# The bias matmuls of two scan layers with 2 rows of operands in place of 128

## The chip, the cores and the metric

The kernel runs on one NeuronCore of one Trainium2 chip. A run's time is the device time of that core in microseconds. The kernel before was timed three times: 2099.6, 2098.84 and 2095.87 us, median 2098.84 us. A lower time is better.

## The reference

Four layers stand in a residual chain over x, of shape (2, 2048, 512), with one conditioning vector per batch row. Two of them are scans over 2048 steps, and they are what this case is about; what is computed, cut to that:

```python
# layer 1 ("rnn"): h0 = the conditioning vector
xw = einsum('ntd,dh->nth', x, Wx) + b
h  = tanh(xw_t + h @ Wh)                    # 2048 steps; x = x + h

# layer 3 ("leaky"): W = [Wh | Wz], leak = 1 - alpha
gate = sigmoid(h @ Wh.T + z_t @ Wz.T + b)
h    = tanh(h * leak + gate * z_t)          # 2048 steps; x = x + h
```

Layer 0 is a gated wavelet step which the kernel folds into a factor on x, and layer 2 is a mixture of experts with two shared experts and a top-2 choice among eight.

## The kernel before

**Order of the stages.** `build` runs `scan_layer` for layer 1 (names `rnn_...`), then `shared_part` 0, `routed_part` and `shared_part` 1 for layer 2, then `scan_layer` again for layer 3 (names `leaky_...`). Each is a block of five instruction streams (SP, POOL, PE, ACT, DVE), written by hand, whose order is the order of the code; semaphores join them.

**How a scan is tiled.** The 2048 steps of the 2 batch rows are cut into 32 segments that run side by side, so that one step works on 64 lanes, and a segment has 64 steps. A warm-up of 24 steps (rnn) or 56 steps (leaky) gives each segment its starting state, the first half of it "rough" (with the high halves of the operands alone). Then comes a round of 64 steps that writes results. Steps go in chunks of 4; one accumulator in PSUM of 128 partitions by 4 blocks by 256 columns holds a chunk. With its warm-up the rnn runs 22 chunks and the leaky layer 30.

**What TensorE does in a step.** `state` (matmuls of line 280, 64 columns each) adds the product of the hidden state with the recurrent weights: 16 in a rough step, 48 in a full one. Then `bulk` prepares a quarter of the next chunk's accumulator: 4 or 12 matmuls of line 264 (256 columns, operands in fp32r), and last one matmul of line 266, which adds the bias. ScalarE and VectorE turn the accumulator into the next hidden state meanwhile, and split the next chunk's x into a high and a low part (lines 364 and 433). In the first step of a chunk `bulk` waits for the last low part (line 433, `x_ready`).

**The bias.** The bias row is scaled and split into a high and a low part in fp16. `b2` (printed as `rnn_b` and `b`) has the high part in partition 0 and the low part in partition 1. In the kernel before it has 128 partitions, of which 126 hold zero: POOL writes zeros into all of them (lines 208 and 1437), DVE waits for that (`b_zeroed`) before it writes row 0, and a DMA brings the low part to row 1. `ones16`, which POOL fills on line 209, is the moving operand, with 2^10 everywhere. So line 266 is a matmul of 128 rows by 128 columns with 256 moving columns, of which 2 rows contribute.

Of the kernel before, what the change touches and what calls it, by code (L numbers as in the profile page):

```python
# [11 lines left out]
F16 = mybir.dt.float16  # L12
I32 = mybir.dt.int32

P = 128
BATCH, TIME, D = 2, 2048, 512
KD = D // P
# [5 lines left out]
CW = CHUNK_STEPS * LANES  # L23
# [16 lines left out]
def scan_layer(nc, name, src, x_in, x_out, cond, ident, ones, warm, rough, leaky, parts, gate=None, ready=None):  # L40
# [11 lines left out]
    with ExitStack() as ctx:  # L52
        sb = lambda n, s, d=F32: ctx.enter_context(nc.sbuf_tensor(f"{name}_{n}", s, d))
        sems = []

        def sem(n):
            sems.append(nc.alloc_semaphore(name=f"{name}_{n}"))
            return sems[-1]
# [3 lines left out]
        if gate:  # L62
            xs = sb("xs", [P, CHUNKS, KD, CW])
            x_hi = [sb(f"x_hi{i}", [P, KD, CW], F32R) for i in range(2)]
            x_lo = [sb(f"x_lo{i}", [P, KD, CW], F32R) for i in range(2)]
            hist = [sb(f"hist{i}", [P, KD, CW]) for i in range(2)]
            xo = [gate["xres"][:, i] for i in range(2)]
            wraw = sb("wraw", [P, 2, KD, D])
            wr_hi, wr_lo = sb("wr_hi", [P, KD, D], F16), sb("wr_lo", [P, KD, D], F16)
            wx_hi, wx_lo = sb("wx_hi", [P, KD, D], F32R), sb("wx_lo", [P, KD, D], F32R)  # L70
            brow, bs = sb("brow", [1, D]), sb("bs", [1, D])
            b_lo, b2 = sb("b_lo", [1, D], F16), sb("b2", [P, D], F16)
            scale, inv_scale = sb("scale", [P, 1]), sb("inv_scale", [P, 1])
        else:
            xs, x_hi, x_lo, hist, xo = (ready[n] for n in ("xs", "x_hi", "x_lo", "hist", "xo"))
            wr_hi, wr_lo, wx_hi, wx_lo, b2, inv_scale, decay = (ready[n] for n in ("wr_hi", "wr_lo", "wx_hi", "wx_lo", "b2", "inv_scale", "decay"))
        ones16 = sb("ones16", [P, CW], F16)
        mx = sb("mx", [P, 4])
# [26 lines left out]
        wr_in, wx_in, b_in = sem("wr_in"), sem("wx_in"), sem("b_in")  # L105
        x_loaded = [sem(f"x_loaded{i}") for i in range(CHUNKS // 2)] if gate else ready["x_loaded"]
        b_zeroed = sem("b_zeroed")
        zeroed, w_chain, w_mm = sem("zeroed"), sem("w_chain"), sem("w_mm")
        wr_hi_ready, wx_hi_ready, wr_ready, wx_ready = sem("wr_hi_ready"), sem("wx_hi_ready"), sem("wr_ready"), sem("wx_ready")
        b_lo_ready, b_ready, h0_ready = sem("b_lo_ready"), sem("b_ready"), sem("h0_ready")  # L110
# [45 lines left out]
        with nc.Block() as block:  # L156
# [48 lines left out]
            @block.gpsimd  # L205
            def _(pool):
                if gate:
                    nc.gpsimd.memset(b2[:], 0.0).then_inc(b_zeroed, 1)
                nc.gpsimd.memset(ones16[:], 2.0 ** 10).then_inc(zeroed, 1)  # L209
                nc.gpsimd.memset(h_hi[:], 0.0).then_inc(zeroed, 1)  # L210
                nc.gpsimd.memset(h_lo[:], 0.0).then_inc(zeroed, 1)
                if leaky:
                    nc.gpsimd.memset(hd[:], 0.0).then_inc(zeroed, 1)
                else:
                    pool.wait_ge(b_lo_ready, 1)
                    pool.dma_start(b2[1:2, :], b_lo[:]).then_inc(b_ready, 16)
# [192 lines left out]
            def _(dve):  # L409
# [62 lines left out]
                if gate:  # L472
# [13 lines left out]
                    dve.wait_ge(b_in, 16)  # L486
                    dve.wait_ge(b_zeroed, 1)
                    link(nc.vector.tensor_scalar(bs[:], brow[:], scale[0:1, 0:1], 2.0 ** -10, ALU.mult, ALU.mult))
# [179 lines left out]
def shared_part(nc, src, part, keep, x_in, x_out, dram):  # L668
# [15 lines left out]
    with ExitStack() as ctx:  # L684
        sb = lambda n, s, d=F32: ctx.enter_context(nc.sbuf_tensor(f"sh{part}_{n}", s, d))
        sem = lambda n: ctx.enter_context(nc.semaphore(f"sh{part}_{n}"))
# [62 lines left out]
        else:  # L749
# [6 lines left out]
            wr_raw, wx_raw = (stage[q % 2][:].rearrange("p (k n) -> p k n", k=KD) for q in (LOADED, LOADED + 1))  # L756
            b_in, b_zeroed, wr_hi_ready, wx_hi_ready, b_lo_ready, split_done = (sem(n) for n in ("b_in", "b_zeroed", "wr_hi_ready", "wx_hi_ready", "b_lo_ready", "split_done"))

# [45 lines left out]
        with nc.Block() as block:  # L804
# [323 lines left out]
            def _(dve):  # L1128
# [195 lines left out]
                def scan_scale(step):  # L1324
# [7 lines left out]
                    elif step == 2:  # L1332
# [6 lines left out]
                        link(nc.vector.tensor_scalar(brow[:], brow[:], lk_scale[0:1, 0:1], 2.0 ** -10, ALU.mult, ALU.mult))  # L1339
                        dve.wait_ge(b_zeroed, 1)  # L1340
                        link(nc.vector.tensor_copy(b2[0:1, :], brow[:]))
# [71 lines left out]
            def _(pool):  # L1413
# [22 lines left out]
                else:  # L1436
                    nc.gpsimd.memset(b2[:], 0.0).then_inc(b_zeroed, 1)
                    for number in range(8 * PART_GROUPS):
# [149 lines left out]
def build(nc, src, out, x2, x3, dram):  # L1588
    with ExitStack() as ctx:
# [11 lines left out]
        sem = lambda n: ctx.enter_context(nc.semaphore(n))  # L1601
# [5 lines left out]
                "ids": sm("ids", [P, TILES], I32), "token_of": sm("token_of", [P, SLOT_TILES], I32), "owner": sm("owner", [1, SLOT_TILES], I32),  # L1607
                "brow": sm("brow", [1, D]), "b_lo": sm("b_lo", [1, D], F16), "b2": sm("b2", [P, D], F16), "decay": sm("decay", [P, KD]),
                "lk_scale": sm("lk_scale", [P, 1]), "lk_inv": sm("lk_inv", [P, 1]), "lk_mx": sm("lk_mx", [P, 4]),
# [86 lines left out]
```

## Time and profile before

| | |
|---|---|
| median of three runs | 2098.84 us |
| the profiled execution | 2099.6 us, of which the span of the profile is 2097.7 us |
| busy share of the span | PE 95%, PE weight loads 58%, DVE 50%, ACT 37%, POOL 10% |
| mean granted TensorE clock | 0.985 |
| the first scan (rnn) | some 28 to 285 us from the start |
| layer 2 | some 285 to 1727 us |
| the second scan (leaky) | some 1728 to 2097 us |

How to read it: PE and PEld are TensorE's matmuls and its weight loads, which overlap. A matmul's listed duration includes its way through the array, so neighbours overlap: what a matmul costs in a dense stretch is the distance from its start to the start of the next. A clock of 1.00 is 2.4 GHz, 0.50 is 1.2 GHz. In a row "128\*128 128x256" is rows by columns of the stationary operand, then the output.

### The profile page before, as it was taken

The page shows a single profiled execution, that of the slowest core. Times are in us where ns is not written, and L with a number is a line of the kernel's source. Part 1 is how long each engine was busy: PE and PEld are TensorE (multiplying, and loading weights), DVE is VectorE, ACT ScalarE, POOL GpSimd, SP SyncE. Part 2 cuts the span into 40 slices and gives each one's busy share as a digit, 9 for nine tenths or more (in the row PEclk, how much of TensorE's full clock was granted, in tenths as well). Part 3 has the DMA queues.
Part 4 walks back from the last instruction along what each step waited for, and adds up shares of the span by engine and source line. Part 5 has one row for each costly group of instructions (what it writes and reads, how often), then busy time and mean ns, then how long its engine had stood idle before and what let it go on. Part 6 is the DMA issues. An engine that isn't in the chain of part 4 may idle for free. (4 is left out here: it accounts for less than half of the span.)

```text
span 2097.7 us, 45098 instructions
## 1 busy us (share of the span) xinstructions
PE 2001.0 (95%) x17984; PEld 1211.5 (58%) x17984; DVE 1047.4 (50%) x2208; ACT 769.7 (37%) x1668; POOL 200.6 (10%) x217
## 2 busy tenths in 40 slices
PE   7999979999999997999999999999999986999997
PEld 5999954444444443444444444444444445999997
DVE  5566646544864553211111165453634426778887
ACT  3333335432122333434443433122111116665554
POOL 0000000000172000211111111020201100000000
PEclk9999999999999998999999999999999999999999
DMA  7033337764442425989999755230301410001001
GB/s 283 13 121 120 121 132 210 196 166 131 141 177 67 160 101 143 225 202 207 203 202 204 163 186 179 81 101 1 137 24 58 144 64 18 3 3 42 40 40 42
DMA packets 242859, 254.28 MB, mean 121 GB/s; under 512 B 194088, under 2 KB 194222, under 8 KB 236048
## 3 DMA queue, kind: packets, MB, share of 16 engines
q1 hardware_dynamic: 229760, 216.60, 35.2%
q0 software_dynamic: 12944, 35.51, 6.2%
q8 instruction: 111, 1.82, 0.4%
q14 instruction: 44, 0.36, 0.1%
HBM read 150.00 MB, written 56.43 MB: 98 GB/s over the span
## 5 line engine op out<-in xcount | busy, mean ns | idle before, releaser
L940 PE MATMUL sh_p<-xh,arena 128*128 128x512 f16 x2048 | 614.6, 382 | 14.9 <-DVE xl L1162 7.2
L940 PE MATMUL sh_p<-xl,arena 128*128 128x512 f16 x1024 | 390.8, 382 | 0.0
L940 PEld LDWEIGHTS sh_p<-xh,arena 128*128 128x128 f16 x2048 | 201.3, 98 | 260.6 <-issue 16.6
L955 PE MATMUL sh_p<-sh_h_hi,arena 128*128 128x512 f16 x1024 | 306.5, 381 | 0.0
L1088 ACT ACTIVATE sh_sig<-sh_p,fac 128x512 f32<-128x512 f32 x128 | 87.9, 687 | 394.2 <-PE sh_p L940 390.3
L1524 PE MATMUL ro_pf<-arena,ro_xt 128*128 x852 | 197.6, 382 | 12.9 <-DMA ro_xt<-xh 11.1
L1580 DVE SCALAR_TENSOR_TENSOR ro_hs<-xres,fac,ro_hs 128x512 f16<-128x512 f32 x71 | 53.3, 751 | 309.3 <-ACT ro_hs L1567 309.3
L1369 DVE SCALAR_TENSOR_TENSOR sh_half_h<-sh_sig,sh_p 128x512 f32<-128x512 f32 x128 | 87.8, 686 | 237.7 <-ACT sh_sig L1088 237.7
L1094 ACT CAST sh_h_hi<-sh_full_h 128x512 f16<-128x512 f32 x128 | 79.0, 618 | 331.4 <-DVE sh_full_h L1372 331.4
L1524 PE MATMUL ro_py<-arena,ro_ht 128*128 x852 | 195.4, 379 | 0.7 <-DMA ro_ht<-ro_hs 0.7
L955 PE MATMUL sh_p<-sh_h_lo,arena 128*128 128x512 f16 x512 | 195.0, 381 | 0.0
L940 PEld LDWEIGHTS sh_p<-xl,arena 128*128 128x128 f16 x1024 | 100.8, 98 | 122.7 <-issue 3.3
L955 PEld LDWEIGHTS sh_p<-sh_h_hi,arena 128*128 128x128 f16 x1024 | 99.7, 98 | 112.0 <-issue 1.9
L1372 DVE TENSOR_TENSOR sh_full_h<-sh_half_h,sh_p 128x512 f32<-128x512 f32 x128 | 88.0, 688 | 136.2 <-PE sh_p L940 135.4
L1524 PEld LDWEIGHTS ro_pf<-arena,ro_xt 128*128 128x128 f16 x852 | 83.9, 98 | 115.5 <-issue 16.8
L264 PE MATMUL leaky_acc<-leaky_x_hi,leaky_wx_hi 128*128 128x256 f32 x480 | 133.7, 309 | 14.6 <-POOL leaky_ones L209 7.6
L1524 PEld LDWEIGHTS ro_py<-arena,ro_ht 128*128 128x128 f16 x852 | 83.3, 98 | 101.4 <-issue 1.2
L1376 DVE TENSOR_TENSOR sh_h_lo<-sh_full_h,sh_h_hi 128x512 f16<-128x512 f32 x128 | 88.6, 692 | 71.4 <-ACT sh_h_hi L1094 71.1
L280 PE MATMUL leaky_acc<-leaky_h_hi,leaky_wr_hi 128*128 128x64 f16 x1920 | 96.9, 193 | 22.2 <-ACT leaky_h_hi L382 19.5
L373 ACT ACTIVATE leaky_gt<-leaky_acc,lk_inv 128x128 f32<-128x128 f32 x240 | 75.0, 363 | 87.2 <-PE leaky_acc L280 84.9
L264 PE MATMUL rnn_acc<-rnn_x_hi,rnn_wx_hi 128*128 128x256 f32 x352 | 101.6, 307 | 2.7 <-ACT rnn_x_hi L364 2.5
L264 PE MATMUL leaky_acc<-leaky_x_hi,leaky_wx_lo 128*128 128x256 f32 x368 | 104.0, 283 | 0.0
(263 smaller groups left out, 3108.7 us busy)
## 6 DMA issues: line engine op xcount, KB each, us to landing
stage<-in_shared_w SPq DMA_DIRECT2D x29, 768.0 KB, 4.7
routed_rows<-xres SPq DMA_DIRECT2D x71, 256.0 KB, 2.5
stage<-in_norms_r SPq DMA_DIRECT2D x16, 1024.0 KB, 4.9
stage<-in_routed_w SPq DMA_DIRECT2D x16, 1024.0 KB, 4.8
stage<-in_norms SPq DMA_DIRECT2D x14, 1024.0 KB, 5.0
arena<-x SPq DMA_DIRECT2D x12, 1024.0 KB, 5.3
rnn_xs<-in_x SPq DMA_DIRECT2D x8, 1024.0 KB, 17.9
x<-xres SPq DMA_DIRECT2D x16, 512.0 KB, 2.7
```

What stands on the lines that cost most here:

```text
L264: nc.tensor.matmul(acc[p][:, m, :], w[:, k, cols], x[p][:, k, :], start=(m % 2 == 0 and k == 0 and x is x_hi and w is wx_hi), stop=False, ...
L280: mm = nc.tensor.matmul(out[m], w[:, k, m * P:(m + 1) * P], h[:, k, at:at + LANES], start=False, stop=(last and k == ks.stop - 1), skip_gr ...
L373: nc.scalar.activation(gt[:, part], acc[p][:, part, cols], ACT.Sigmoid, scale=inv_scale[:, 0:1]).then_inc(g_ready, 1)
L940: mm = nc.tensor.matmul(p1[u % P1][:], arena[:, w:w + P], x[slot(gl)][:, :, k, :], start=(j == 0), stop=(j == 3 * KD - 1))
L955: mm = nc.tensor.matmul(p2[m][:], arena[:, w:w + P], h[n % 2][:], start=(i == 0 and j == 0), stop=(i == HID - 1 and j == 2))
L1088: nc.scalar.activation(sig[n % 2][:], p1[2 * n % P1][:], ACT.Sigmoid, scale=fac[:, 0:1]).then_inc(sig_ready, 1)
L1094: nc.scalar.copy(h_hi[n % 2][:], full_h[n % 2][:]).then_inc(hh_ready, 1)
L1369: nc.vector.scalar_tensor_tensor(half_h[n % 2][:], sig[n % 2][:], 2.0 ** -41, p1[2 * n % P1][:], ALU.mult, ALU.mult).then_inc(p1_free, 1)
L1372: nc.vector.tensor_tensor(full_h[n % 2][:], half_h[n % 2][:], p1[(2 * n + 1) % P1][:], ALU.mult).then_inc(p1_free, 1)
L1376: nc.vector.tensor_tensor(h_lo[n % 2][:], full_h[n % 2][:], h_hi[n % 2][:], ALU.subtract).then_inc(h_ready, 1)
L1524: mm = nc.tensor.matmul(out, a[:, lhs + k * P:lhs + (k + 1) * P], experts[:, bass.ds(e, 1), w0 + w + k * D:w0 + w + (k + 1) * D].rearrange ...
L1580: nc.vector.scalar_tensor_tensor(hs[t % 2][:, D:2 * D], h[t % 2], fac[:, 3:4], hs[t % 2][:, 0:D], ALU.mult, ALU.subtract).then_inc(hs_read ...
```

## The change

`b2` and `ones16` get 2 partitions in place of 128, in both scans. Line 266 is then a matmul over 2 rows. The two fills of `b2` with zeros and the semaphore `b_zeroed` go, with both waits for it. No other line changes.

```diff
-            b_lo, b2 = sb("b_lo", [1, D], F16), sb("b2", [P, D], F16)
+            b_lo, b2 = sb("b_lo", [1, D], F16), sb("b2", [2, D], F16)
...
-        ones16 = sb("ones16", [P, CW], F16)
+        ones16 = sb("ones16", [2, CW], F16)
...
-        b_zeroed = sem("b_zeroed")
...
-                if gate:
-                    nc.gpsimd.memset(b2[:], 0.0).then_inc(b_zeroed, 1)
                 nc.gpsimd.memset(ones16[:], 2.0 ** 10).then_inc(zeroed, 1)
...
                     dve.wait_ge(b_in, 16)
-                    dve.wait_ge(b_zeroed, 1)
                     link(nc.vector.tensor_scalar(bs[:], brow[:], scale[0:1, 0:1], 2.0 ** -10, ALU.mult, ALU.mult))
...
-                        dve.wait_ge(b_zeroed, 1)
                         link(nc.vector.tensor_copy(b2[0:1, :], brow[:]))
...
                 else:
-                    nc.gpsimd.memset(b2[:], 0.0).then_inc(b_zeroed, 1)
                     for number in range(8 * PART_GROUPS):
...
-                "brow": sm("brow", [1, D]), "b_lo": sm("b_lo", [1, D], F16), "b2": sm("b2", [P, D], F16), "decay": sm("decay", [P, KD]),
+                "brow": sm("brow", [1, D]), "b_lo": sm("b_lo", [1, D], F16), "b2": sm("b2", [2, D], F16), "decay": sm("decay", [P, KD]),
```

POOL's stream from the end of `routed_part` into the leaky scan, before (`b` is `b2`, the DMA rows are 64 gathers of `shared_part` 1):

```order
L1476 DMA xl<-x_rows,token_of 128x1024
L1471 UNCONDITIONAL_BRANCH
L1412 UNCONDITIONAL_BRANCH
L1437 MEMSET b 128x512
L1444 DMA arena<-routed_rows,slots 128x512 x64
L804 UNCONDITIONAL_BRANCH
L205 UNCONDITIONAL_BRANCH
L209 MEMSET leaky_ones 128x256
L210 MEMSET leaky_h_hi 128x264
```

The same place with the change:

```order
L1470 DMA xl<-x_rows,token_of 128x1024
L1465 UNCONDITIONAL_BRANCH
L1407 UNCONDITIONAL_BRANCH
L1438 DMA arena<-routed_rows,slots 128x512 x64
L800 UNCONDITIONAL_BRANCH
L204 UNCONDITIONAL_BRANCH
L206 MEMSET leaky_ones 2x256
L207 MEMSET leaky_h_hi 128x264
```

The fill of `b` ahead of the gathers is gone, and that of `leaky_ones` is one of 2 partitions. At the head of the first scan the fill of `rnn_b` goes in the same way.

## Rows read from the trace of the kernel before

**Rows 1.** The page: the chain of waits that ended last, by line.

```profile
PE leaky_acc L264 4%; PE leaky_acc L280 4%; DVE leaky_gz L525 1%; ACT leaky_h_hi L382 1%; DVE leaky_arg L528 1%; ACT leaky_hist L384 1%; DVE leaky_xo L541 1%; ACT leaky_gt L373 1%; DVE leaky_x_lo L433 1%; PE leaky_acc L266 0%; DVE leaky_hd L536 0%; DVE leaky_h_lo L533 0%; DVEq L432 0%; DVEq L532 0%; ACTq L371 0%
```

**Rows 2.** Windows, line 266 on TensorE: stretch, its length, busy (count), clock, DMA.

```profile
28.00:43.00 15.00, 3.87 (x12) 0.89 0.80 322
44.00:276.00 232.00, 21.52 (x76) 1.00 0.24 88
1729.00:1787.00 58.00, 8.39 (x28) 0.97 0.06 19
1789.00:1797.00 8.00, 1.13 (x4) 1.00 0.01 2
1797.00:2090.00 293.00, 24.87 (x88) 1.00 0.07 28
```

**Rows 3.** Timeline of TensorE, a full step of the rnn: start, duration, line.

```profile
230.16 0.28 PE L264 MATMUL rnn_acc<-rnn_x_lo,rnn_wx_hi 128*128 128x256 f32 x1
230.28 0.28 PE L266 MATMUL rnn_acc<-rnn_ones,rnn_b 128*128 128x256 f16 x1
230.40 0.65 PE L280 MATMUL rnn_acc<-rnn_h_hi,rnn_wr_hi 128*128 128x64 f16 x16
230.89 0.65 PE L280 MATMUL rnn_acc<-rnn_h_hi,rnn_wr_lo 128*128 128x64 f16 x16
```

**Rows 4.** Timeline of TensorE around line 309, 128 rows by 4 columns.

```profile
264.24 0.28 PE L266 MATMUL rnn_acc<-rnn_ones,rnn_b 128*128 128x256 f16 x1
264.45 0.38 PE L309 MATMUL rnn_pm<-ident,rnn_mxs 128*4 128x128 f32 x2
264.76 0.66 PE L280 MATMUL rnn_acc<-rnn_h_hi,rnn_wr_hi 128*128 128x64 f16 x16
```

**Rows 5.** Timeline of TensorE around line 312, 4 rows by 128 columns.

```profile
270.83 0.28 PE L266 MATMUL rnn_acc<-rnn_ones,rnn_b 128*128 128x256 f16 x1
271.04 0.38 PE L312 MATMUL rnn_pm<-rnn_diag,ones 4*128 4x4 f32 x2
271.36 0.66 PE L280 MATMUL rnn_acc<-rnn_h_hi,rnn_wr_hi 128*128 128x64 f16 x16
```

**Rows 6.** Timeline of TensorE around line 1008 (1 row), and around 1012 (128 rows).

```profile
1443.78 0.38 PE L940 MATMUL sh_p<-xl,arena 128*128 128x512 f16 x1
1444.09 0.38 PE L1008 MATMUL sh_px<-lk_mx,ones 1*128 1x1 f32 x2
...
525.94 0.38 PE L940 MATMUL sh_p<-xl,arena 128*128 128x512 f16 x1
526.16 0.61 PE L1012 MATMUL sh_px<-arena 128*128 128x128 f32 x4
```

**Rows 7.** Timeline of TensorE, rough steps of the rnn and of the leaky scan.

```profile
33.82 0.28 PE L266 MATMUL rnn_acc<-rnn_ones,rnn_b 128*128 128x256 f16 x1
33.99 0.66 PE L280 MATMUL rnn_acc<-rnn_h_hi,rnn_wr_hi 128*128 128x64 f16 x16
...
1734.68 0.94 PE L280 MATMUL leaky_acc<-leaky_h_hi,leaky_wr_hi 128*128 128x64 f16 x16 [0.67 <-ACT leaky_h_hi L382]
```

**Rows 8.** Timeline of TensorE, leaky scan: the last rough steps, then full ones.

```profile
1792.03 0.81 PE L280 MATMUL leaky_acc<-leaky_h_hi,leaky_wr_hi 128*128 128x64 f16 x16
...
1847.23 0.64 PE L280 MATMUL leaky_acc<-leaky_h_lo,leaky_wr_hi 128*128 128x64 f16 x16
1847.87 0.39 PE L264 MATMUL leaky_acc<-leaky_x_hi,leaky_wx_hi 128*128 128x256 f32 x1
```

**Rows 9.** Waits of TensorE from 1790 to 2090 us: total, times, longest.

```profile
PE leaky_acc L264 <- DVE leaky_x_lo L433: 6.6, 14, 0.5
```

**Rows 10.** Timeline of POOL, then waits, at the head of the second shared part.

```profile
1199.32 0.52 POOL L1437 MEMSET b<- 128x512 f16 x1 [37.95 <-POOLq L1471]
1200.00 0.95 POOL L1444 DMA_INDIRECT arena<-routed_rows,slots  x1 [0.15 <-issue]
...
DVE arena L1275 <- DMA arena<-routed_rows,slots: 4.0, 1, 4.0
```

More of the change, by code:

```diff
@@ L756, in shared_part @@
             wr_raw, wx_raw = (stage[q % 2][:].rearrange("p (k n) -> p k n", k=KD) for q in (LOADED, LOADED + 1))
-            b_in, b_zeroed, wr_hi_ready, wx_hi_ready, b_lo_ready, split_done = (sem(n) for n in ("b_in", "b_zeroed", "wr_hi_ready", "wx_hi_ready", "b_lo_ready", "split_done"))
+            b_in, wr_hi_ready, wx_hi_ready, b_lo_ready, split_done = (sem(n) for n in ("b_in", "wr_hi_ready", "wx_hi_ready", "b_lo_ready", "split_done"))
         CHOSEN = 13
```

## The prediction

> **What bounds the kernel now.** I read the page's chain first, then the timeline of TensorE in both scans, step by step, and last the places where a matmul of few rows or few columns already stands between ordinary ones. In the chain [rows 1] the reader is to see that the end of the kernel, the leaky scan, hangs first on TensorE itself (lines 264 and 280, 4% each); DVE and ACT follow in small parts. The timeline of a full step [rows 3] shows why: line 266 starts 0.12 us after the last matmul of line 264, line 280 starts 0.12 us after line 266, and each batch of 16 follows the one before by 0.49 us. Nothing idles. A hidden state is ready by the time `bulk` ends, and so whatever lengthens `bulk` lengthens the step. The same pattern holds for the rnn's full steps and for most of the leaky scan's. The exceptions stand below, each with its row.
>
> Line 266 is issued 208 times [rows 2]: 12 + 76 in the rnn, 28 + 4 + 88 in the leaky scan. That is 21.52 us busy for the 76, or 0.28 us each, but a listed duration is no price here. The price is the distance to the next start, 0.12 us.
>
> **Part 1: the matmul over 2 rows.** The stream of 256 columns is as long with 2 rows as with 128, so I expect no gain in the stream. The question is what it costs that this matmul uses a part of the array (32 rows by 128 columns) other than its neighbours' (128 by 128). The trace before has such places.
>
> Leaving line 266 for another part: in [rows 4] line 309 (part of 128 by 32) starts 0.21 us after line 266, and in [rows 5] line 312 (part of 32 by 128) does so too. Line 280, in the common part, starts after 0.12 us [rows 3]. So the edge costs 0.09 us.
>
> Entering a part of 32 rows: in [rows 6] line 1008, with 1 row, starts 0.31 us after a matmul of 512 columns. Line 1012, of 128 rows by 128 columns, starts 0.22 us after the same kind. That is again 0.09 us. Both have a wait on a semaphore ahead of them, so it is not the wait that makes the difference. It is not the kind of number either: both are f32.
>
> After the edge the first 16 matmuls of line 280 last 0.66 us together [rows 4, 5] and 0.65 us otherwise [rows 3], 0.01 us. The change gives every line 266 an edge on both sides: 0.09 + 0.09 + 0.01 = 0.19 us. This is the value I take, since all its pieces are read beside matmuls of the same length.
>
> The bounds of this unit. From below: a single edge is paid, 0.09 us. From above: the two small matmuls of line 312 take 0.32 us from their first start to line 280 [rows 5], and they move 4 columns each. If one line 266 took as long in its new part, it would cost 0.32 - 0.12 = 0.20 us behind it, with 0.10 us as above: 0.30 us.
>
> The Trainium skill states under "TensorEngine Tiling (Array Packing)", section "Tiling Modes", that "changing tiling mode (not just tile) drains the TensorE". The 0.09 us at each edge in rows 4 to 6 agree with a drain, and by them it isn't a full one, as a matmul of 256 columns is listed with 0.28 us, which is 0.07 us more than the 0.21 us at which the next one starts. The same page advises row tiling for contractions of at most 64; here no second tile runs beside the first, so nothing is won by it.
>
> What of it lies on the path:
> - rnn, before the first step: 4 (the first 4 of the 12). PE runs straight through: 4 x 0.19 = 0.8 us.
> - rnn, rough steps: 8. Line 280 starts 0.17 us after line 266 there [rows 7] in place of 0.12, so PE waits 0.05 us for the hidden state, which hides as much: 8 x 0.14 = 1.1 us.
> - rnn, the other 76: full `bulk`, PE dense. For 74 the whole unit, 14.1 us. The two ahead of lines 309 and 312 [rows 4, 5] pay their leaving edge already: 2 x 0.09 = 0.2 us. Sum of the rnn: 16.2 us.
> - leaky, before the first step: 4 of the 28, 0.8 us. The other 24 are in rough steps in which PE idles 0.67 us for the hidden state [rows 7]: nothing. If that cover were gone, 4.6 us.
> - leaky, the 4 full `bulk` pieces in the last rough steps: the 16 matmuls of line 280 last 0.81 us [rows 8] in place of 0.65, as their second half waits 0.16 us for its half of the state. A line 266 that ends later eats that up first: 4 x 0.03 = 0.1 us.
> - leaky, 88 in full steps. In 14 of them PE then waits up to 0.5 us for the low part of x, 6.6 us in all or 0.47 us each [rows 9]. That low part is made behind the hidden state of the step, which had its start before this line 266, so it comes no later and the unit is hidden. The 88 make 22 chunks, so 8 chunk ends are left, most of them in the warm-up. There line 264 starts 0.64 us after the batch of line 280 [rows 8] in place of 0.49: 0.15 us of the unit are hidden, 0.04 us remain, 0.3 us in all. The other 66 pay the whole: 12.5 us. Sum of the leaky scan: 0.8 + 0.1 + 0.3 + 12.5 = 13.7 us.
>
> Together 16.2 + 13.7 = 29.9 us. With a unit of 0.09 us the same list gives 7.4 + 6.3 = 13.7 us, with 0.30 us 25.6 + 22.8 = 48.4 us.
>
> **Part 2: the fills.** The fill of `b` goes, 0.52 us, and with it the first gather starts 0.5 us earlier than 1200.00 [rows 10]. DVE waits 4.0 us for what these gathers bring, PE stands still meanwhile, and this is the only moment of the second shared part at which anyone waits for them: -0.5 us, or 0 if the transfers are held up by others on the way. The fill of `rnn_b` lies at the start of the kernel, long before PE's first `bulk`, with transfers and weight work of DVE between: 0. The fills of the ones have as many columns as before, and the DVE waits for `b_zeroed` were long satisfied: 0.
>
> **The sum.** 29.9 - 0.5 = 29.4 us on the profiled execution of 2099.6 us (0.8 us above the median) is 2129.0 us. Against the median, 2128.2 us: I predict 2128 us. With the low unit it is 2098.84 + 13.7 - 0.5 = 2112 us, with the high one and no gain in part 2 it is 2147 us.
>
> **The rivals.**
> - *Rows make no difference.* The edges of rows 4 to 6 would come from something those places share (f32 in small pieces, results for a chain that others wait for), and a fp16 matmul of 2 rows would run like one of 128. Part 2 alone is left: 2098.3 us. Against it: line 1012 is f32 with a wait too, and pays nothing. For it: no row shows a fp16 matmul of few rows. The Trainium skill speaks for this one: "TensorE: Matmul & The Clock Gate", section "LDWEIGHTS (loading the stationary operand)", has the load's time depend on the columns alone, so that 32 rows cost what 128 do.
> - *Shorter, on the other side.* The weight load of 2 rows might be quicker, and the edges free. The distance of 0.12 us would fall to half of the 0.22 us that 512 columns take [rows 6], 0.11 us, before and behind line 266. That is 0.02 us in some 170 exposed places, 3.4 us, with part 2 3.9 us: 2094.9 us. It decides only if an edge costs less than 0.01 us, and rows 4 to 6 show 0.09.
> - *A full emptying of the array.* If the next matmul started only at the listed end of the one before, each edge would cost 0.28 - 0.12 = 0.16 us, the unit 0.33 us, and the sum 53.4 us less the 0.5 us of part 2: 2152 us. Rows 4 and 5 show a start 0.07 us ahead of that end, but from a part of 128 rows only.
> - *Hidden by the state.* If in the leaky scan's full steps the hidden state came late enough to hide the unit, only the rnn and the 4 pieces before the first leaky step would pay, 2098.8 + 16.2 + 0.8 - 0.5 = 2115 us. Against it: line 280 starts without a pause behind line 266 in them.
>
> **How the numbers follow.** Forecast (both edges, unit 0.16 to 0.30) 0.70, one edge or hidden in the leaky scan 0.07, full emptying 0.08, rows make no difference 0.11, shorter 0.04. The range 2112 to 2147 us leaves out the last three, of which the full emptying may fall inside in part, some 2 in 10. A measurement of this kernel can tell about 0.2%, 4 us, from no change. Faster by more than that: 0.03, most of the shorter case. Within: 0.11. Slower: 0.86, the rest.
>
> **What would show it.** In the timeline of the changed kernel the matmul of 2 rows starts about 0.21 us behind the last of `bulk`, and the recurrent one 0.21 us behind it, with each full step of the rnn 0.19 us longer. In the rough steps of the leaky scan the idle time before the recurrent matmuls is about 0.48 us, and these steps are no longer than before. The 14 waits for the low part shrink to 0.3 us each. The first gather starts near 1200.00 - 0.5 us plus what the rnn has lost. Distances of 0.12 us on both sides would make the prediction wrong, and so would a distance behind line 266 over 0.3 us.

## The result, and the profile after

The changed kernel takes 2130.96 us (median of four runs, 2128.48 to 2132.01), the kernel before 2099.07 us (median of four, 2095.87 to 2099.6). The ratio is 1.0153, with a 95% interval of 1.0136 to 1.0171. It is 32 us slower; 29 us were forecast. The profiled execution took 2128.01 us, with a span of 2126.1 us, 28.4 us more than the span before.

The page of the kernel after, first its busy times and then its chain of waits, which answers to [rows 1]:

```profile
PE 2037.1 (96%) x17984; PEld 1210.5 (57%) x17984; DVE 1048.1 (49%) x2208; ACT 769.9 (36%) x1668; POOL 197.9 (9%) x215
...
PE leaky_acc L277 6%; PE leaky_acc L261 6%; DVE leaky_gz L521 1%; PE leaky_acc L263 1%; ACT leaky_gt L370 1%; ACT leaky_h_hi L379 1%; DVE leaky_arg L524 1%; ACT leaky_hist L381 0%; DVE leaky_x_lo L430 0%; DVE leaky_xo L537 0%; DVE leaky_hd L532 0%; DVE leaky_h_lo L529 0%; DVEq L521 0%; PE leaky_pm L330 0%; DVEq L141 0%
```

The lines have moved up by three: 264, 266 and 280 are now 261, 263 and 277. The count of matmuls is the same, yet PE is busy for 36 us more (2001.0 us before). Lines 261 and 277 have 6% of the chain each in place of 4%, and the bias matmul has gone from 0% to 1%: PE has become a longer piece of the path that ends the kernel.

The timeline of TensorE in the kernel after, for two steps of the rnn and for the place around line 309, which is line 312 before (start, duration, line):

```profile
230.53 0.28 PE L263 MATMUL rnn_acc<-rnn_ones,rnn_b 2*128 2x256 f16 x1
...
233.59 0.28 PE L261 MATMUL rnn_acc<-rnn_x_lo,rnn_wx_hi 128*128 128x256 f32 x1
233.81 0.28 PE L263 MATMUL rnn_acc<-rnn_ones,rnn_b 2*128 2x256 f16 x1
234.02 0.66 PE L277 MATMUL rnn_acc<-rnn_h_hi,rnn_wr_hi 128*128 128x64 f16 x16
...
286.60 0.28 PE L263 MATMUL rnn_acc<-rnn_ones,rnn_b 2*128 2x256 f16 x1
286.72 0.28 PE L309 MATMUL rnn_pm<-rnn_diag,ones 4*128 4x4 f32 x2
286.93 0.66 PE L277 MATMUL rnn_acc<-rnn_h_hi,rnn_wr_hi 128*128 128x64 f16 x16
```

From the last matmul on x to the bias matmul it is 0.22 us (233.59 to 233.81), and 0.21 us on to the recurrent one. In [rows 3] both distances were 0.12 us. The listed duration is 0.28 us in both kernels, so the loss doesn't show in it. A full rnn step takes 3.28 us (230.53 to 233.81), and 3.09 us before. The three rows at 286 us show the converse: the matmul of line 309 has 4 rows, and so the same part of the array as the bias matmul ahead of it. It starts 0.12 us behind. In [rows 5], behind a bias matmul of 128 rows, it took 0.21 us.

TensorE's weight loads show a part of how this comes about. The load for the first recurrent matmul, before and then after:

```profile
230.29 0.64 PEld L280 LDWEIGHTS rnn_acc<-rnn_h_hi,rnn_wr_hi 128*128 128x128 f16 x16
```

```profile
234.01 0.54 PEld L277 LDWEIGHTS rnn_acc<-rnn_h_hi,rnn_wr_hi 128*128 128x128 f16 x16
```

Before, it starts 0.11 us ahead of its matmul (230.40) and runs beside the bias matmul. After, it starts only 0.01 us ahead (234.02): it no longer runs beside the bias matmul, which has another part now. The loads themselves didn't change their length by much: the one for a bias matmul is listed with 96 ns for 128 rows, 97 for 65, 93 for 64 and 91 for 2 (medians in the rnn). On the way in this explains nothing yet, since the load for the bias matmul starts together with its matmul in both kernels; there load and matmul are both 0.09 us later, and the reason stays open.

Where the 28.4 us of the span lie. A scan starts with its first matmul on x; every later bound is the start of ScalarE's operation that makes the hidden state of a step (line 382 before, 379 after). So a stage "first `bulk`" holds the recurrent matmuls of the first step too:

| stage | before, us | after, us | difference | forecast |
|---|---|---|---|---|
| up to the first `bulk` | 28.8 | 26.6 | -2.2 | 0 |
| rnn: first `bulk` (4 pieces) | 4.70 | 6.93 | +2.2 | +0.8 |
| rnn: rough steps | 19.58 | 21.76 | +2.2 | +1.9 |
| rnn: full steps | 231.00 | 244.51 | +13.5 | +13.5 |
| layer 2 | 1444.44 | 1441.38 | -3.1 | -0.5 |
| leaky: first `bulk` | 5.84 | 7.80 | +2.0 | +0.8 |
| leaky: rough steps | 64.83 | 66.71 | +1.9 | +0.1 |
| leaky: full steps of the warm-up | 87.08 | 91.01 | +3.9 | } +12.8 |
| leaky: the round of 64 steps | 203.27 | 210.91 | +7.6 | } |
| the tail | 8.17 | 8.52 | +0.4 | 0 |

The first half of the rnn's warm-up, 12 steps, is its rough stage here: 8 steps with a light `bulk` and 4 of the 74 places that pay the whole unit, so 8 x 0.14 + 4 x 0.19 = 1.9 us of the forecast stand in it, and 70 x 0.19 + 0.2 = 13.5 us behind it. The two scans with the tail grew by 33.7 us, where 29.9 us were forecast. In the full steps the forecast is 1.3 us too high in all, and in the short stages at the start of each scan it is 4.7 us too low. Two stages gave some time back: the start 2.2 us and layer 2 3.1 us.

### The profile page after: what moved, and what is told of

Same layout as the page of the kernel before. It is cut to its first block and busy times, and to the rows that moved or that the text cites. A ratio compares the mean times of both kernels' runs of the same rounds, so it can differ in the third digit from the quotient of the medians.

```text
span 2126.1 us, 45095 instructions
## 1 busy us (share of the span) xinstructions
PE 2037.1 (96%) x17984; PEld 1210.5 (57%) x17984; DVE 1048.1 (49%) x2208; ACT 769.9 (36%) x1668; POOL 197.9 (9%) x215
## 5 line engine op out<-in xcount | busy, mean ns | idle before, releaser
L379 ACT ACTIVATE rnn_h_hi<-rnn_acc,rnn_inv_scale 128x256 f16<-128x256 f32 x88 | 41.6, 473 | 179.1 <-PE rnn_acc L277 179.1
```

The lines of the kernel that those rows point to most:

```text
L379: nc.scalar.activation(h_hi[:, part, BATCH:], pre_act, ACT.Tanh, scale=in_scale).then_inc(hi_ready, 1)
```

## The experiments

Times are medians. Each is compared with runs of the kernel before on the same chip.

### Is it the number of rows, or the part of the array?

The kernel before, with the two operands of the bias matmul cut to 65 rows (first kernel) or to 64 rows (second). The fills with zeros stay. With 65 rows the matmul carries the part of 128 rows by 128 columns, as before; with 64 rows it carries one of 64 by 128.

```diff
-            b_lo, b2 = sb("b_lo", [1, D], F16), sb("b2", [P, D], F16)
+            b_lo, b2 = sb("b_lo", [1, D], F16), sb("b2", [65, D], F16)
...
-        ones16 = sb("ones16", [P, CW], F16)
+        ones16 = sb("ones16", [65, CW], F16)
...
```

> The kernel before with 65 partitions in place of 128 for the bias rows and the ones; the program then still uses the array part of 128 rows by 128 columns for the bias matmul. Theory 1 (each change of the array part costs an edge): no edges, 2099 us within 2 us, distances of 0.12 us on both sides of the bias matmul. Theory 2 (any stationary operand that leaves rows of the array empty costs time): as with 2 rows, 2131 us, or about half way, 2115 us, if the cost goes with the number of rows.

Measured: 2098.66 against 2097.63 us, ratio 1.0009 [0.9997, 1.0021]. No change.

> The same with 64 partitions, one fewer; the program now uses a part of 64 rows by 128 columns for the bias matmul. Theory 1 (edges): 2131 us within 3 us, distances of 0.21 us on both sides. Theory 2 (cost with the rows left empty): the same time as with 65 rows. Theory 3 (only a part of 32 rows costs): 2099 us.

Measured: 2132.58 against 2097.63 us, ratio 1.0163 [1.0137, 1.0189]. The timeline of TensorE in the kernel with 65 rows, then in that with 64:

```profile
172.00 0.28 PE L264 MATMUL rnn_acc<-rnn_x_lo,rnn_wx_hi 128*128 128x256 f32 x1
172.13 0.28 PE L266 MATMUL rnn_acc<-rnn_ones,rnn_b 65*128 65x256 f16 x1
```

```profile
176.80 0.28 PE L264 MATMUL rnn_acc<-rnn_x_lo,rnn_wx_hi 128*128 128x256 f32 x1
177.01 0.28 PE L266 MATMUL rnn_acc<-rnn_ones,rnn_b 64*128 64x256 f16 x1
177.22 0.66 PE L280 MATMUL rnn_acc<-rnn_h_hi,rnn_wr_hi 128*128 128x64 f16 x16
```

Between 65 and 64 rows the distance to the bias matmul jumps from 0.13 to 0.21 us, and the whole loss of the change appears with it. The number of rows does nothing: 64 rows cost what 2 do, and 65 what 128 do. Both kernels keep the fills, so these don't make the loss either. That leaves the part of the array. In the rnn's full steps the load for the first recurrent matmul starts 0.11 us ahead of it with 65 rows and together with it with 64.

### Is it one edge on each side?

The kernel after, with a second matmul of 2 rows behind each bias matmul. Its moving operand is zero, so it adds nothing.

```diff
                     mm = nc.tensor.matmul(acc[p][:, m, :], b2[:, cols], ones16[:], start=False, stop=False, skip_group_check=True)
+                    mm = nc.tensor.matmul(acc[p][:, m, :], b2[:, cols], zero16[:], start=False, stop=False, skip_group_check=True)
```

> The changed kernel with a second bias matmul of 2 rows directly behind each bias matmul, its moving operand all zeros, so that the result stays. Theory 1 (edges only): the second one stands 0.11 us behind the first and adds 0.11 us in the some 170 exposed places, 19 us: 2150 us. Rival (every matmul of few rows pays, wherever it stands): 0.21 us for each, or a whole unit of 0.31 us, 36 to 53 us: 2167 to 2184 us.

Measured: 2158.86 us, ratio 1.0293 [1.0276, 1.031]. The timeline of TensorE in this kernel:

```profile
188.14 0.28 PE L265 MATMUL rnn_acc<-rnn_ones,rnn_b 2*128 2x256 f16 x1
188.26 0.27 PE L266 MATMUL rnn_acc<-rnn_zero,rnn_b 2*128 2x256 f16 x1
188.46 0.66 PE L280 MATMUL rnn_acc<-rnn_h_hi,rnn_wr_hi 128*128 128x64 f16 x16
```

The second one starts 0.12 us behind the first, without an edge, and the way out, with its one edge, takes 0.20 us once. Its weight load starts at 188.15, 0.11 us ahead of it, so within a part of 32 rows the load does run beside a matmul. So this matmul of 2 rows is no slower than one of 128; the edge belongs to the change of part, not to the matmul. The full steps of the rnn took 252.65 us, 8.1 us over the kernel after for the 72 places in this stage: 0.11 us each, as expected. The total is some 9 us higher than expected all the same. The rough stages explain much of it: that of the leaky scan is 5.1 us longer than in the kernel after, that of the rnn 3.3 us. The former, in windows of that kernel (stretch, its length, busy times with counts of PE, PEld, DVE, ACT and POOL, granted clock, DMA share, GB/s):

```profile
1749.00:1810.00 61.00, 56.31 (x462) 41.67 (x462) 29.50 (x101) 29.84 (x97) 1.33 (x5) 0.50 0.10 36
```

For 61 us TensorE was granted 0.50, that is 1.2 GHz, and the stage took 71.8 us where the kernel after has 66.7.

### Fewer edges: the four bias matmuls of a chunk together

The kernel after, with the four bias matmuls of a chunk issued in a row ahead of its x products. The same with 128 rows tells the price of the grouping.

```diff
+                    if m == 0:
+                        for b in range(KD):
+                            nc.tensor.matmul(acc[p][:, b, :], b2[:, b * P:(b + 1) * P], ones16[:], start=(b % 2 == 0), stop=False, skip_group_check=True)
...
-                            nc.tensor.matmul(acc[p][:, m, :], w[:, k, cols], x[p][:, k, :], start=(m % 2 == 0 and k == 0 and x is x_hi and w is wx_hi),
-                                             stop=False, skip_group_check=True)
-                    mm = nc.tensor.matmul(acc[p][:, m, :], b2[:, cols], ones16[:], start=False, stop=False, skip_group_check=True)
+                            mm = nc.tensor.matmul(acc[p][:, m, :], w[:, k, cols], x[p][:, k, :], start=False,
+                                                  stop=False, skip_group_check=True)
```

> The changed kernel with the four bias matmuls of a chunk (2 rows each) issued together ahead of the chunk's first matmul of x, in place of one behind each quarter. Theory 1 (edges): 2 edges per chunk in place of 8, 52 chunks; 0.2 us for each chunk that doesn't hide it, less than 10 us over the kernel before: 2105 to 2109 us, distances of 0.11 us between the four. Rival (every matmul of few rows pays): 2131 us as with the change.

Measured: 2112.23 us, ratio 1.0074 [1.0058, 1.0091].

> The kernel before (128 rows) with the four bias matmuls of a chunk issued together ahead of the chunk's first matmul of x. Theory 1 (edges come only with a part of fewer rows): 2099 us within 3 us, distances of 0.11 us between the four and no more than 0.12 us to their neighbours. Rival (the grouping itself costs, as it puts three more matmuls into the first step of a chunk): about the 2112 us of the grouped kernel with 2 rows.

Measured: 2103.34 against 2098.72 us, ratio 1.0022 [1.0012, 1.0031]. The timeline of TensorE, with 2 rows and then with 128:

```profile
164.71 0.65 PE L279 MATMUL rnn_acc<-rnn_h_lo,rnn_wr_hi 128*128 128x64 f16 x16
165.29 0.61 PE L260 MATMUL rnn_acc<-rnn_ones,rnn_b 2*128 2x256 f16 x4
165.82 0.39 PE L264 MATMUL rnn_acc<-rnn_x_hi,rnn_wx_hi 128*128 128x256 f32 x1
166.04 0.28 PE L264 MATMUL rnn_acc<-rnn_x_hi,rnn_wx_lo 128*128 128x256 f32 x1
```

```profile
161.41 0.65 PE L282 MATMUL rnn_acc<-rnn_h_lo,rnn_wr_hi 128*128 128x64 f16 x16
161.89 0.60 PE L263 MATMUL rnn_acc<-rnn_ones,rnn_b 128*128 128x256 f16 x4
162.24 0.36 PE L267 MATMUL rnn_acc<-rnn_x_hi,rnn_wx_hi 128*128 128x256 f32 x1
162.44 0.28 PE L267 MATMUL rnn_acc<-rnn_x_hi,rnn_wx_lo 128*128 128x256 f32 x1
```

From the batch of recurrent matmuls to the bias it is 0.58 us with 2 rows and 0.48 with 128 (164.71 to 165.29, 161.41 to 161.89), and from there to the second x matmul 0.75 and 0.55 us. So a chunk pays 0.10 us on entering and 0.20 us on leaving, 0.30 us for all four bias matmuls, where the single ones pay 4 x 0.19 = 0.76 us. The exit is dearer than the 0.09 us at the single places. Behind it stands the first x matmul of a chunk in place of a recurrent one; whether that is the reason isn't settled. The ratio fell from 1.0153 to 1.0074, and 1.0022 of it is the grouping's own price, which lies in the leaky round: 206.5 us in place of 203.3 with 128 rows, since the bias of all four pieces now stands in the first step of a chunk, which takes 4.03 us there in place of 3.78. In the rnn's full steps, which fill 18 chunks, 2 rows cost 235.16 - 229.88 = 5.3 us over 128, 0.29 us a chunk. But the clock plays a part too, as a window of the rough leaky stage of the kernel with 2 rows shows (granted clock 0.50):

```profile
1765.00:1795.00 30.00, 28.22 (x238) 23.37 (x239) 18.27 (x61) 16.98 (x56) 0.00 (x0) 0.50 0.00 1
```

### What does the clock cost in that stage?

Both kernels with 2 rows, with three more matmuls of 256 columns, here called idle ones, added to the rough leaky steps, where PE otherwise waits for the state. Their results are read by nobody.

```diff
+                        if leaky and rough and rough_chunk(q + 1):
+                            for _ in range(3):
+                                nc.tensor.matmul(pm[:, 0:256], wr_hi[:, 0, 0:P], wr_hi[:, 1, 0:256], start=True, stop=True)
```

> The grouped kernel with 2 rows and the same 3 idle matmuls in each rough step of the leaky scan. Its 28 rough steps took 72.2 us, with the clock at 0.50 for 55 us of that stage and the stretch ahead of it, against 64.8 us in the kernel before. Theory 1 (low clock): clock 1.00 in these steps, about 65 us for them, and 2105 us. Rival (the grouping makes these steps long, by three matmuls more in the first step of a chunk): 2112 us, and the stage stays near 72 us.

Measured: 2107.28 us, ratio 1.0042 [1.0026, 1.0059]. A window over the same stage of this kernel:

```profile
1737.00:1800.00 63.00, 52.64 (x702) 41.09 (x699) 43.31 (x144) 41.85 (x138) 0.00 (x0) 1.00 0.01 2
```

The granted clock is 1.00 throughout this window, and the stage takes 66.56 us in place of 72.19. The total falls by 5.0 us (by 6.7 us if the two ratios are compared, whose intervals just touch), which is about this difference. So the low clock cost the grouped kernel some 5 us there, and more work on TensorE was the remedy.

> The changed kernel with 3 matmuls of 256 columns, whose result nobody reads, behind the quarter of the next chunk in each rough step of the leaky scan, where TensorE otherwise idles 0.57 us. Theory 1 (in the changed kernel the clock falls to 1.2 GHz for part of these steps, and the low clock costs the last 2 to 3 us of its time): the granted clock stays at 1.00 in them, the 28 rough steps take about 65 us (66.7 in the profile of the changed kernel), 2128 us. Rival (the idle time hides the low clock): 2131 us as before.

Measured: 2129.22 us, ratio 1.0149 [1.0126, 1.0172], against 2130.96 and 1.0153 for the kernel after. The rough leaky steps ran at 2.4 GHz and took 65.9 us in place of 66.7, and the mean clock of its runs was 0.981 to 0.983. Four further runs of the kernel after had 0.973 to 0.976, where its profiled one had 0.983. The intervals overlap widely, so this pair doesn't show by itself what the clock costs the kernel after.

### Taking the bias off TensorE

The kernel before, where ScalarE writes the bias into the accumulator ahead of the x products, which then add to it. It does so for 35 of the 52 chunks; the others keep their bias matmuls of 128 rows.

```diff
-                    mm = nc.tensor.matmul(acc[p][:, m, :], b2[:, cols], ones16[:], start=False, stop=False, skip_group_check=True)
+                    if plain:
+                        mm = nc.tensor.matmul(acc[p][:, m, :], b2[:, cols], ones16[:], start=False, stop=False, skip_group_check=True)
...
+                def seed(a, half):
+
+                    nc.scalar.copy(acc[a][:, 2 * half:2 * half + 2, :], bcol[:, 2 * half:2 * half + 2].unsqueeze(2).broadcast_to([P, 2, CW])).then_inc(seeded, 1)
```

> The kernel before (128 rows) without the bias matmul for 35 of the 52 chunks (all whose accumulator is filled in full steps, but the first of each scan): ScalarE writes the bias into the accumulator ahead of them, half an accumulator at a time (0.7 us each), and the matmuls of x add to it. Theory 1 (a full step is as long as TensorE's work in it): 140 bias matmuls of 0.12 us go, of which some 14 were hidden, 15 us; 2084 us, or up to 2090 us if ScalarE's writes delay the first step of a chunk. Rival (ScalarE's chain to the hidden state then sets the step): 2099 us or more.

Measured: 2087.86 against 2098.72 us, ratio 0.9945 [0.9925, 0.9964]. It beats both kernels. ScalarE's and TensorE's timeline, then a wait of TensorE in the leaky scan (total, times, longest):

```profile
172.55 0.60 ACT L379 COPY rnn_acc<-rnn_bcol 128x512 f32<-128x512 f32 x1
...
172.93 0.28 PE L270 MATMUL rnn_acc<-rnn_x_lo,rnn_wx_hi 128*128 128x256 f32 x1
173.06 0.66 PE L287 MATMUL rnn_acc<-rnn_h_hi,rnn_wr_hi 128*128 128x64 f16 x16
...
PE leaky_acc L270 <- DVE leaky_x_lo L467: 10.3, 22, 0.6
```

The recurrent matmul follows the last one on x by 0.13 us and nothing stands between them. The rnn's full steps took 223.3 us in place of 231.0. In the leaky scan the gain is small (201.55 us for the round in place of 203.27). There the step now waits for what was only just in time: 10.3 us for the low part of x, where [rows 9] has 6.6 us. The Trainium skill, under "PSUM — Partial Sum Buffer", section "The four PSUM rules", says that a write by ScalarE doesn't change the bits that decide between adding and overwriting, so that a matmul without the start flag adds to it wherever an earlier matmul left them set. This kernel rests on that rule; no row here shows the bits themselves.

### The fill ahead of the gathers

The kernel before with its fill of `b2` behind the first gathers of the second shared part rather than ahead of them, and the kernel before once more.

```diff
-                    nc.gpsimd.memset(b2[:], 0.0).then_inc(b_zeroed, 1)
                     for number in range(8 * PART_GROUPS):
...
+                        if number == 2:
+                            nc.gpsimd.memset(b2[:], 0.0).then_inc(b_zeroed, 1)
```

> The kernel before with POOL's fill of the bias rows in the second shared part moved behind its first four gathers. The question is how long the first multiply-add of gathered rows on VectorE waits for them: 4.0 us in the kernel before, 3.8 to 3.9 us with 64 or 65 rows and with 128 grouped, 1.6 us in the kernel with ScalarE's writes (fill in all of them), and 2.1, 0.7 and 0.6 us in three kernels without the fill. Theory 1 (the fill ahead of the gathers costs 2 to 3 us there, far more than its 0.52 us): 0.6 to 2.1 us. Theory 2 (the fill costs nothing, as the first gather is issued 0.6 us behind the head of the block with it and without): 1.6 to 4.0 us, by chance.

Measured: 2093.78 against 2098.31 us, ratio 0.9979 [0.9967, 0.9991].

> The same kernel once more, to see how much the wait changes from one execution to the next. Theory 1: 0.6 to 2.1 us again. Theory 2: anywhere between 0.6 and 4.0 us.

Measured: 2095.94 us in one run; DVE waited 1.5 us for the gathers.

> The kernel before once more. Theory 1: VectorE waits 3.8 to 4.0 us for the gathered rows. Theory 2: anywhere between 0.6 and 4.0 us.

Measured: 2098.41 us in one run; DVE waited 3.7 us. POOL's and DVE's timeline in the kernel with the late fill, then in this second look at the kernel before:

```profile
1202.39 0.94 POOL L1445 DMA_INDIRECT arena<-routed_rows,slots  x1 [38.79 <-POOLq L1472]
1203.64 0.95 POOL L1445 DMA_INDIRECT arena<-routed_rows,slots  x1 [0.30 <-issue]
...
1207.62 0.54 POOL L1441 MEMSET b<- 128x512 f16 x1
1208.08 0.49 DVE L1275 TENSOR_SCALAR arena<-arena,gsel 128x512 f32<-128x512 f32 x1 [0.61 <-DMA arena<-routed_rows,slots]
```

```profile
1200.06 1.98 POOL L1444 DMA_INDIRECT arena<-routed_rows,slots  x1 [0.30 <-issue]
```

With the fill ahead of it the second gather takes 1.98 us to issue, without it 0.95 us. In the profiles of this study, the wait of DVE was 3.7 to 4.0 us in five with the fill ahead (two of before, 65 rows, 64 rows, 128 grouped), and 0.6 to 2.1 us in seven with no fill or a late one. One kernel doesn't fit: the one with the bias by ScalarE kept its fill ahead and yet waited only 1.6 us, and with the late fill 1.6 us again. So the order matters in most cases and something else can undo it; what that is stays open.

The same late fill in the kernel with the bias by ScalarE:

> The kernel in which ScalarE writes the bias (2087.86 us), with POOL's fill of the bias rows behind its first four gathers as well. If the two gains add, the fill's 1.9 to 3.3 us of waiting for gathered rows go too, less the 2.4 us that the profile of the kernel with ScalarE's writes was already ahead there (a wait of 1.6 in place of 4.0 us): 2084 to 2087 us, a ratio of 0.993 to 0.995 to the kernel before. If they don't add: 2088 us.

Measured: 2088.73 against 2099.13 us, ratio 0.9953 [0.994, 0.9967], no better than 2087.86 us without the late fill. The two gains don't add. It fits that this kernel's second gather was issued in 0.95 us already, with its fill ahead of it.

## Why the prediction came out as it did

- **The unit at the full clock: right.** 0.09 us on entering the part and 0.09 us on leaving it were forecast. The trace has 0.22 and 0.21 us where 0.12 us stood on each side. The experiments with 65 and 64 rows and with the doubled matmul show that it is the change of part. This agrees with the rule of the Trainium skill, "TensorEngine Tiling (Array Packing)", section "Tiling Modes", that changing the mode drains TensorE.
- **Not a full emptying: right.** The next matmul starts 0.07 us ahead of the listed end of the bias matmul (233.81 + 0.28 - 234.02). In the two places around lines 309 and 312 one edge was already paid, as forecast, and at the second of them the step even became shorter, from 3.49 to 3.40 us, where the forecast added 0.09 us: the bias matmul and the one of 4 rows now share a part.
- **Rows make no difference: this rival fell.** As such it is true (a kernel of 64 rows and one of 2 cost the same, and the doubled matmul stands 0.12 us behind the first), but it leaves out the neighbours. The Trainium skill, "TensorE: Matmul & The Clock Gate", section "LDWEIGHTS (loading the stationary operand)", has the time of a weight load depend on the columns and not on the rows. The trace agrees nearly, with 91 to 97 ns from 2 to 128 rows. What changed is when the next load may start.
- **The full steps: right in the rnn, 1.3 us too high in the leaky scan.** Forecast 13.5 and 12.8 us, measured 13.5 and 11.5. The full steps within a chunk of the leaky round took 3.07 us (21 of them) or 3.09 us (24) before, and 3.25 us after: 0.18 or 0.16 us, as some 0.02 us of slack stood in the longer ones. The 14 waits for the low part of x hid the unit, and shrank as forecast. Waits of TensorE in the kernel after:

```profile
PE leaky_acc L261 <- DVE leaky_x_lo L430: 4.5, 14, 0.4
```

  That is 0.32 us each, where 0.3 us was forecast and [rows 9] has 0.47.

- **The unit at the low clock: mis-sized.** The sum used 0.19 us everywhere. At the start of each scan TensorE runs at 1.2 GHz, and the edges are larger there. The timeline of TensorE after, then before:

```profile
27.72 0.39 PE L263 MATMUL rnn_acc<-rnn_ones,rnn_b 2*128 2x256 f16 x1
28.04 1.22 PE L261 MATMUL rnn_acc<-rnn_x_hi,rnn_wx_hi 128*128 128x256 f32 x4
29.19 0.39 PE L263 MATMUL rnn_acc<-rnn_ones,rnn_b 2*128 2x256 f16 x1
29.51 1.22 PE L261 MATMUL rnn_acc<-rnn_x_hi,rnn_wx_hi 128*128 128x256 f32 x4
```

```profile
29.58 1.20 PE L264 MATMUL rnn_acc<-rnn_x_hi,rnn_wx_hi 128*128 128x256 f32 x4
30.59 0.44 PE L266 MATMUL rnn_acc<-rnn_ones,rnn_b 128*128 128x256 f16 x1
30.68 1.20 PE L264 MATMUL rnn_acc<-rnn_x_hi,rnn_wx_hi 128*128 128x256 f32 x4
```

  Four x matmuls and their bias take 1.47 us after (28.04 to 29.51) and 1.10 us before (29.58 to 30.68). The unit is 0.37 us, twice the forecast's 0.19. The forecast's terms of 0.8 us for the first four places measured 2.2 us in the rnn and 2.0 us in the leaky scan, a part of which is the clock of the next point.
- **The low clock: longer in the rnn, and by chance in the leaky scan.** The forecast took the clock as before. Windows around the start of the rnn and of the leaky scan, after and then before:

```profile
24.00:35.00 11.00, 8.46 (x53) 6.28 (x53) 10.69 (x23) 3.71 (x11) 0.00 (x0) 0.53 1.04 412
1738.00:1753.00 15.00, 11.69 (x82) 8.87 (x82) 3.44 (x14) 3.49 (x12) 1.07 (x4) 0.55 0.31 120
1799.00:1806.00 7.00, 6.37 (x49) 5.41 (x49) 4.99 (x17) 3.99 (x13) 0.00 (x0) 0.52 0.00 0
```

```profile
24.00:35.00 11.00, 7.69 (x72) 6.99 (x71) 9.51 (x24) 4.02 (x12) 0.00 (x0) 0.84 1.04 413
1725.00:1733.00 8.00, 4.52 (x30) 4.19 (x31) 0.42 (x3) 0.00 (x0) 1.08 (x4) 0.57 0.63 240
```

  With levels of 0.5 and 1.0, a mean of 0.53 over 11 us is 10.3 us at the low one, and before, with 0.84, it is 3.5 us. That explains why the rnn's first stage lost more than four units of 0.37 us. From the rnn's first `bulk` to the end of its rough steps the low clock lasted 6.8 to 13.7 us in the four profiles with bias matmuls of 2 or 64 rows behind each quarter, and 3.4 to 4.6 us in the other ten, so here it seems to come with the change; why is not shown.

  In the leaky scan 0.55 over 15 us is 13.5 us and 0.52 over 7 us another 6.7 us, some 20 us with the stretch ahead of the scan, against 6.9 us before. This difference is not the change's. Counted over the same stretch, the second profile of the kernel before and the one of 65 rows had some 20 us too, at 2098.4 and 2098.6 us in all. In these two the first `bulk` stage took 6.47 us and the rough steps 65.4 us, each 0.6 us more than in the first profile of before. Against them the kernel after lost 1.3 us in each of the two stages, and not 2.0 and 1.9; four units of 0.37 us are 1.5 us. What makes the clock fall in one run and not in another is open.
- **The rough leaky steps: the cover held, its size was off.** The unit was to hide in the idle time, leaving 0.48 us of it. The timeline of TensorE after:

```profile
1772.18 0.94 PE L277 MATMUL leaky_acc<-leaky_h_hi,leaky_wr_hi 128*128 128x64 f16 x16 [0.57 <-ACT leaky_h_hi L379]
1772.95 0.72 PE L261 MATMUL leaky_acc<-leaky_x_hi,leaky_wx_hi 128*128 128x256 f32 x4
1773.60 0.28 PE L263 MATMUL leaky_acc<-leaky_ones,b 2*128 2x256 f16 x1
```

  The idle time is 0.57 us, 0.10 less than in [rows 7]. Only the entering edge delays anything here, since PE is empty when the recurrent matmul comes. The step stayed at 2.27 us. The 1.9 us that the stage grew by lie where the clock was low.
- **Part 2: the sign was right, the working wrong.** The forecast was -0.5 us, by a first gather that starts earlier by as much. POOL's and DVE's timeline in the kernel after, where [rows 10] has the same place before:

```profile
1215.79 0.94 POOL L1438 DMA_INDIRECT arena<-routed_rows,slots  x1 [37.91 <-POOLq L1465]
1217.04 0.95 POOL L1438 DMA_INDIRECT arena<-routed_rows,slots  x1 [0.31 <-issue]
...
1222.94 0.49 DVE L1271 TENSOR_SCALAR arena<-arena,gsel 128x512 f32<-128x512 f32 x1 [2.07 <-DMA arena<-routed_rows,slots]
```

  Counted from ScalarE's first operation of this part, which starts at 1199.34 us before and at 1215.17 us after, the first gather starts 0.66 and 0.62 us later, so only 0.04 us were won there. The second one is what changed: it is issued in 0.95 us and not in 1.98. The wait of 4.0 us fell to 2.1, and with the late fill to 0.6 and 1.5. The wait fell by 1.9 us here, and by up to 3.4 us between other profiles. The rest of layer 2's -3.1 us is within what this layer varies by: from 1436 to 1449 us between the profiles of this study, whose kernels differ in it by the fill at most.
- **The start: -2.2 us, not forecast.** The profiled execution of the kernel after had a part of its first matmuls at 2.4 GHz: a group of eight on the conditioning vector took 3.59 us in place of 5.20. It isn't the missing fill: the profiles of the grouped kernel of 128 rows and of the late fill, both with the full fill at this place, had their first `bulk` at 26.5 and 25.9 us.

The sum was 2129.0 us for the profiled execution and 2128.01 us was measured. That closeness is partly luck: the scans and the tail cost 3.8 us more than forecast (of which some 1.2 us are the leaky scan's clock, which two profiles of 128 and 65 rows had as well), and the start and layer 2 gave back 4.8 us more. In the median of further runs, at a clock of 0.973 to 0.976, the kernel stands 3 us above the forecast. The kernels whose rough stage ran at the low clock (doubled, 0.970; grouped, 0.976) lost 5 us there, so a stage like theirs would explain it. As these runs left no trace, this is argued and not shown.

## What to carry to other kernels

Before a small matmul is cut down to the rows it needs, look at its neighbours: between matmuls of 128 rows the one of this case costs two edges of 0.09 us at 2.4 GHz, and padding with zeros to 65 rows or more costs nothing here. If small ones can't be avoided, put them side by side, so that the edges are paid once, or move their work to an engine that waits. Price such a unit at both clock levels, and ask of each place whether PE is dense there: in the steps that wait for the state, it was free.

## What the runs showed of the hardware

- An edge between parts of the array is not a fixed time. At 2.4 GHz it costs 0.09 us on either side of a matmul of 256 columns; at 1.2 GHz both together cost 0.37 us, twice as much.
- Behind a bias matmul in the same part the next weight load starts 0.11 us ahead of its matmul; behind one in another part it starts 0.01 us ahead (recurrent matmuls at 230.40 us before, 234.02 us after).
- Neighbours in the same 32-row part have no edge, even when the one is fp16 with 2 rows and 256 columns and the next f32 with 4 rows and 4 columns (286.60 to 286.72 us).
- In five profiles with a fill of 0.52 us on POOL ahead of the indirect gathers the second gather took 1.98 or 1.99 us to issue, and 0.95 us in the eight without it or with a late one; DVE waited 3.7 to 4.0 us in the five for the rows and 0.6 to 2.1 us in the eight. One profile had the fill and 0.95 us.
- Idle matmuls in the steps that wait made a kernel faster by 5 us: 2112.23 to 2107.28 us, with the granted clock at 1.00 where it had been 0.50 over most of one stage. The same matmuls gave the kernel after nothing that its runs show (2130.96 and 2129.22 us).
